# A graph network in fp32 on one core: the transposes of two node stages as plain products with the identity

## The chip, the cores and the metric

The kernel runs on one core of one Trainium2 chip, in one launch. The metric is the device time of that launch in microseconds (us), as the median of several executions. "The profiled execution" is a single one that was taken with the hardware profiler; all rows below come from it.

## The reference

The input is a graph of 6250 nodes (256 features each, fp32) and 100000 edges, sorted by `dst`. Two layers follow one another, each behind a layer norm and a ReLU and each added to its input:

```
h = relu(layernorm(x))
x = x + attention(h, Wq, bq, Wk, bk, Wv, bv, src, dst)      # softmax per dst, summed per dst
h = relu(layernorm(x))
x = x + hyperbolic(h, edge_weight, src, dst, att_w1, att_w2, mlp_w1, mlp_w2)
```

In the second layer each edge needs two projections of its end nodes, `share * (h @ att_w1[0:256])` and `share * (h @ att_w1[256:512])`, where `share` is a number per node (its norm through an arcosh). The edge messages are summed per `src`. At the end each node does

```
agg = (h * weight_sum - message_sum) / 100
mlp = silu(agg @ mlp_w1 + mlp_b1) @ mlp_w2 + mlp_b2
out = x + expmap(self_term + mlp)
```

Everything is fp32.

## The kernel before

Nodes are cut into 50 blocks of 127 rows, and five groups of ten blocks make a round each (`RB = 10`, `ROUNDS = 5`, `HALF = 5`). The program is a row of stages with a barrier between them: sorting of the edges with the q, k, v products in it, the attention over edges (L1984 and others), the **stage between the layers** (`mid_stage`, L1028), the messages over edges (L2468 and others) and the **last stage** (`fin_stage`, L1365). A stage writes out one instruction list per engine by hand; engines wait on each other through semaphores, and no scheduler reorders anything. The change touches only `mid_stage` and `fin_stage`.

A product on TensorE (PE) contracts over partitions, so a block of nodes x features must be turned (features x nodes) before it can be multiplied by a weight matrix. A helper `turn` does this: two transposes of 128 x 128 into PSUM for a block of 127 x 256. ScalarE (ACT) then copies the turned block from PSUM into SBUF (`evacuate`), and PE multiplies it with the weights.

**`mid_stage`.** For group g, in order: ACT normalizes the ten blocks into `hm` (L1262), `turn(n)` turns block n (L1347), ACT copies it to `hT` (L1283), PE makes four products per block, two projections of two halves each (L1359, 128x256 out), VectorE (DVE) scales one projection into `tab_c` (`near_out`, L1219) and ACT the other into `bt` (`far_out`, L1294). PE's list is: for n in 0..49, wait for `hT` of block n and for `near_out` and `far_out` of block n - 2, four products of block n, then `turn(n + 2)`. So PE runs two blocks ahead in turning. `near_out` and `far_out` of a group's first block wait for `share` of that group (`share_in`), which DVE works out in a chain of small instructions after the group before is finished (`node_terms`, `grow`, `settle`), with ACT's square roots and logarithm in between. DVE also does two large instructions of the next group between the `near_out`s: `new_x` (ahead of block 2) and `means` (L1144, ahead of block 4). ACT follows the last `far_out` of a group with the last squares of the next norm (L1273) and two copies of turned blocks.

**`fin_stage`.** PE's list is one loop over p:

```
for p in range(NB + 6):
    turn(p)                 # y -> pt -> hT,  waits xc_in: p // HALF + 1
    project(p - 1)          # hT -> p1, bias + 2 products, then ACT silu
    turn(p - 4)             # silu(p1) -> pt -> sT
    project(p - 5)          # sT -> p2, bias + 2 products
```

`turn` is L1707 in both places, the bias product in bf16 L1711, the others L1713. DVE's list is a loop over n: `aggregate(n + 10)` makes a new `y` for PE (L1496; after each five, L1502 releases PE's `xc_in`), `support(n)` takes PE's second result for block n (L1527), and at n = 11, 21, 31, 41, 51 (`chain_of`) comes `angles`, a chain of some thirty small instructions with square root and exponentials on ACT, and `residual` (L1582). ACT's loop runs five steps ahead of DVE's: the copies of the turned blocks (L1623), silu (L1630), squares (L1636), scaling (L1647).

Each fp32 product of PE stands in the profile as two pairs of a weight load (PEld) and a matmul; I call one of them a half product. A transpose stands there as one pair.

Of the kernel before, what the change touches and what calls it, by code (L numbers as in the profile page):

```python
# [15 lines left out]
P = 128  # L16
# [1011 lines left out]
def mid_stage(nc, m):  # L1028

    with Stage(nc, "mid") as ctx:  # L1030
# [6 lines left out]
        hm = sb("hm", [P, 2, RB, XB])  # L1037
# [8 lines left out]
        pt = pb("pt", [P, 2, 512])  # L1046
# [14 lines left out]
        with nc.Block() as block:  # L1061
# [272 lines left out]
            @block.tensor  # L1334
            def _(pe):
                T = nc.tensor
                pe.wait_ge(w_in, 48)
                pe.wait_ge(cleared, 1)

                def turn(n):  # L1340

                    g, b = divmod(n, RB)
                    pe.wait_ge(normed, n + 1)
                    if n >= 2:
                        pe.wait_ge(evac, n - 1)
                    for c in range(2):
                        last = T.transpose(pt[:, n % 2, c * P:(c + 1) * P], hm[:, g % 2, b, c * P:(c + 1) * P], m.ident[:, :])  # L1347
                    last.then_inc(turned, 1)

                turn(0)  # L1350
                turn(1)
                for n in range(NB):
                    pe.wait_ge(evac, n + 1)
                    if n >= 2:
                        pe.wait_ge(c_out, n - 1)
                        pe.wait_ge(b_out, n - 1)
                    for s in range(2):
                        for c in range(2):
                            last = T.matmul(pj[:, 2 * (n % 2) + s, 0:DIM], hT[:, n % 4, c, :], wts[:, s, c, :], start=(c == 0), stop=(c == 1))  # L1359
                    last.then_inc(proj, 1)  # L1360
                    if n + 2 < NB:
                        turn(n + 2)


def fin_stage(nc, m):  # L1365

    with Stage(nc, "fin") as ctx:
# [15 lines left out]
        pt = pb("pt", [P, 4, 512])  # L1383
# [28 lines left out]
        with nc.Block() as block:  # L1412
# [284 lines left out]
            @block.tensor  # L1697
            def _(pe):
                T = nc.tensor
                pe.wait_ge(made, 4)  # L1700
                pe.wait_ge(bias_in, 16)

                def turn(n, rows, pt_half, turned, evac):
                    if n >= 2:
                        pe.wait_ge(evac, n - 1)
                    for c in range(2):
                        last = T.transpose(pt[:, 2 * pt_half + n % 2, c * P:(c + 1) * P], rows[:, c * P:(c + 1) * P], m.ident[:, :])  # L1707
                    last.then_inc(turned, 1)

                def project(n, bank, hT_, layer, proj):  # L1710
                    T.matmul(bank, ones3[:, :], bias[:, layer * DIM:(layer + 1) * DIM], start=True, stop=False)  # L1711
                    for c in range(2):
                        last = T.matmul(bank, hT_[:, n % 4, c, :], wts[:, layer, c, :], start=False, stop=(c == 1))  # L1713
                    last.then_inc(proj, 1)

                for p in range(NB + 6):
                    if p < NB:
                        pe.wait_ge(xc_in, p // HALF + 1)
                        turn(p, y[:, p], 0, turned1, evac1)
                    n = p - 1  # L1720
                    if 0 <= n < NB:
                        pe.wait_ge(evac1, n + 1)
                        if n >= 4:
                            pe.wait_ge(silu_in, (n - 4) // 2 + 1)
                        project(n, p1[:, (n // 2) % 2, (n % 2) * DIM:(n % 2 + 1) * DIM], hT, 0, proj1)
                    n = p - 4
                    if 0 <= n < NB:
                        pe.wait_ge(silu_in, n // 2 + 1)
                        turn(n, sl[:, n % 4], 1, turned2, evac2)
                    n = p - 5  # L1730
                    if 0 <= n < NB:
                        pe.wait_ge(evac2, n + 1)
                        if n >= 2:
                            pe.wait_ge(o_in, n - 1)
                        project(n, p2[:, n % 2, 0:DIM], sT, 1, proj2)
# [1066 lines left out]
```

## Time and profile before

| | |
|---|---|
| median of 3 runs | 4397.48 us (4384.08, 4397.48, 4400.19) |
| the profiled execution: its own time | 4393.03 us |
| its span, first to last instruction | 4390.9 us |
| PE busy in the span | 3112.1 us (71%), 12662 matmuls |
| DVE, ACT, POOL busy | 3425.3 (78%), 2219.6 (51%), 1963.6 us (45%) |
| mean granted clock of PE | 0.854 of full speed |

A granted clock of 1.00 is PE's upper level of 2.4 GHz, one of 0.50 the lower of 1.2 GHz. Times in rows are in us from the start of the span unless marked ns. A busy share over the whole span mixes stages with different limits, so the stages are read one by one below. "[3.62 <-DVE low L1502]" behind an instruction means that its engine had been idle for 3.62 us and that line 1502 of DVE released it. Recorded matmuls overlap in time, so the pace of PE is read from the starts of its instructions, not from their durations.

### The profile page before, as it was taken

To read this page: it belongs to the slowest core of one execution; us is meant where nothing else is said; L and a number is where in the kernel's file an instruction comes from. 1 tells how busy PE (TensorE), PEld (TensorE's weight loads), DVE (VectorE), ACT (ScalarE), POOL (GpSimd) and SP (SyncE) were. 2 spreads that over 40 slices of the span, in tenths; PEclk is the share of its full clock that TensorE was granted. 3 is DMA by queue.
4 is the path that set the end of the run, shared out by engine and by line. 5 is a ranking of instruction groups with operands and counts; after the bars stand their busy time and mean duration, and the time that the engine had idled before them with its cause. 6 is when DMAs were issued, how large, how long until landed. Compare 5 with 4: busy or idle time off the path is not lost. (4 is left out here: it accounts for less than half of the span.)

```text
span 4390.9 us, 55730 instructions
## 1 busy us (share of the span) xinstructions
PE 3112.1 (71%) x12662; PEld 2485.7 (57%) x12662; DVE 3425.3 (78%) x9147; ACT 2219.6 (51%) x5988; POOL 1963.6 (45%) x2404
## 2 busy tenths in 40 slices
PE   3534443776676667666764769889898988998865
PEld 2434332555555545454553657777777777777754
DVE  8999995777777767777776558888888888888877
ACT  3245541443444434434444646666665666666557
POOL 1000003555565555555550066666666666666400
PEclk9777776888888878888887989999999999999988
DMA  2111005666666555566654466565555555665361
GB/s 62 36 52 36 13 24 163 181 186 185 182 200 187 177 176 182 176 185 187 195 170 125 120 181 165 163 164 163 162 164 165 162 164 160 167 163 164 100 126 57
DMA packets 295232, 635.64 MB, mean 145 GB/s; under 512 B 78196, under 2 KB 147122, under 8 KB 294656
## 3 DMA queue, kind: packets, MB, share of 16 engines
q0 software_dynamic: 141312, 463.96, 37.0%
q1 hardware_dynamic: 153602, 168.11, 13.6%
q8 instruction: 117, 1.92, 0.2%
q14 instruction: 201, 1.65, 0.1%
HBM read 587.26 MB, written 44.65 MB: 144 GB/s over the span
## 5 line engine op out<-in xcount | busy, mean ns | idle before, releaser
L2375 POOL DMA_INDIRECT area<-d_xr,col x880 | 897.4, 1020 | 729.6 <-DVE area L2612 279.0
L1938 POOL DMA_INDIRECT low<-d_qv,col x516 | 523.2, 1014 | 423.1 <-DVE at_pv L2108 245.9
L2468 PE MATMUL ms_near_a<-low,ms_hotT 128*128 x1760 | 561.9, 402 | 130.1 <-DVE area L2581 79.2
L1984 PE MATMUL at_out<-at_pv,at_hot 128*128 128x264 f32 x1760 | 583.6, 463 | 43.9 <-DVE area L2150 34.4
L1964 PE MATMUL at_kx<-area,tab_c 128*128 x1760 | 531.3, 432 | 32.7 <-ACT tab_c L2038 27.6
L2469 PE MATMUL ms_near_c<-tab_c,ms_hotT 128*128 x1760 | 554.1, 398 | 0.0
L1938 POOL DMA_INDIRECT tab_c<-d_qv,col x352 | 355.4, 1010 | 267.1 <-DVE at_pv L2108 163.3
L2468 PEld LDWEIGHTS ms_near_a<-low,ms_hotT 128*128 128x128 f32 x1760 | 341.6, 198 | 213.7 <-issue 163.9
L1964 PEld LDWEIGHTS at_kx<-area,tab_c 128*128 128x128 f32 x1760 | 388.0, 223 | 118.6 <-issue 41.3
L1984 PEld LDWEIGHTS at_out<-at_pv,at_hot 128*128 128x128 f32 x1760 | 374.1, 226 | 124.5 <-issue 36.7
L2488 PE MATMUL ms_out<-ms_more,ms_hot 128*128 128x257 f32 x1408 | 378.7, 393 | 65.4 <-DVE ms_hot L2602 53.9
L2150 DVE SCALAR_TENSOR_TENSOR area<-area,at_keep,at_out 128x264 f32 x440 | 212.7, 484 | 249.8 <-remote 144.7
L2578 DVE TENSOR_TENSOR ms_more<-area,ms_near_a 128x514 f32<-128x514 f32 x352 | 240.0, 682 | 197.6 <-DMA by_src_rec<-sort_wr 118.4
L2510 ACT COPY area<-area 128x2 f32<-128x2 f32 x440 | 82.3, 187 | 612.3 <-DVE area L2581 504.6
L2469 PEld LDWEIGHTS ms_near_c<-tab_c,ms_hotT 128*128 128x128 f32 x1760 | 351.9, 200 | 56.3
L2059 ACT ACTIVATE at_pw<-at_ps 128x128 f32<-128x128 f32 x55 | 15.3, 278 | 717.0 <-PE at_ps L2011 463.3
L2488 PEld LDWEIGHTS ms_out<-ms_more,ms_hot 128*128 128x128 f32 x1408 | 270.1, 195 | 127.0 <-issue 80.0
L2612 DVE CUSTOM_DVE_ANT_0 area<-area 128x256 f32<-128x256 f32 x880 | 337.8, 421 | 4.9 <-ACT area L2523 4.8
L2535 ACT ACTIVATE ms_junk<-ms_more 128x255 bf16<-128x255 f32 x704 | 282.2, 402 | 9.0
L2602 DVE TENSOR_SCALAR ms_hot<-ramp,col,area 128x128 f32<-128x128 f32 x880 | 266.1, 354 | 5.5 <-PE ms_out L2488 1.1
L2048 ACT ACTIVATE at_hot<-ramp,col 128x128 f32<-128x128 f32 x880 | 267.4, 386 | 4.0 <-PE at_out L1984 4.0
L2471 PE MATMUL ms_near_c<-area,ident 128*128 128x256 f32 x880 | 267.7, 386 | 0.0
(362 smaller groups left out, 6629.8 us busy)
## 6 DMA issues: line engine op xcount, KB each, us to landing
tab_c<-by_dst_marks SPq DMA_DIRECT2D x110, 512.0 KB
ms_near_no<-by_src_near SPq DMA_DIRECT2D x110, 224.0 KB
area<-d_xr,col POOLq DMA_INDIRECT x880
d_qv<-low SPq DMA_DIRECT2D x10, 1120.0 KB, 5.0
low<-d_qv,col POOLq DMA_INDIRECT x528
d_xr<-mid_hm SPq DMA_DIRECT2D x5, 1128.8 KB, 5.7
tab_c<-d_qv,col POOLq DMA_INDIRECT x352
first_x<-in_x_dram SPq DMA_DIRECT2D x5, 1120.0 KB
```

What stands on the lines that cost most here:

```text
L1938: pool.indirect_dma_start(out=ring[t.slot][:, k, :], out_offset=None, in_=m.d_qv, in_offset=bass.IndirectOffsetOnAxis(ap=col[:, t.h, k, 0: ...
L1964: last = TE.matmul(kx[:, p, k * DIM:(k + 1) * DIM], hotT[:, t.h % 2, (SPAN * p + k) * P:(SPAN * p + k + 1) * P], m.keys[:, bass.ds(at, DIM ...
L1984: last = TE.matmul(out[:, p % 2, 0:AW], hot[:, t.h % 2, j, :], pv[:, t.h % 2, j].rearrange("p h d -> p (h d)"), start=(k == 0), stop=(k == ...
L2048: A.activation(hot[:, t.h % 2, k, :], m.ramp[:, :], ACT.Abs, scale=-1.0, bias=col[:, t.h, k, 1:2].bitcast(F32)).then_inc(far_rows, 1)
L2375: pool.indirect_dma_start(out=far_rows(t, p)[:, k, :], out_offset=None, in_=m.d_xr, in_offset=bass.IndirectOffsetOnAxis(ap=col[:, t.h, SPA ...
L2468: TE.matmul(near_a[:, (SPAN * p + k) % 4, 0:TW], rows, m.tab_a[:, bass.ds(at, TW)], start=True, stop=True)
L2469: last = TE.matmul(near_c[:, p % 2, k * DIM:(k + 1) * DIM], rows, m.tab_c[:, bass.ds(at, DIM)], start=True, stop=p % 2 == 0)
L2471: last = TE.matmul(near_c[:, p % 2, k * DIM:(k + 1) * DIM], m.ident[:, :], far_rows(t, p)[:, k, XB:XW], start=False, stop=True)
L2488: last = TE.matmul(out[:, p % 2, 0:TW], hot[:, j, :], dd[t.slot][:, j, 0:TW], start=(k == 0), stop=(k == SPAN - 1))
L2535: AC.activation(junk[:, k, 1:DIM], dd[t.slot][:, SPAN * p + k, 1:DIM], ACT.Square, accum_out=SQ[:, t.wslot, at:at + 1]).then_inc(squared, 1)
L2602: V.tensor_scalar(hot[:, k, :], m.ramp[:, :], col[:, t.h, k, 1:2].bitcast(F32), cs[:, t.wslot, at:at + 1], ALU.is_equal, ALU.mult).then_in ...
L2612: V.tensor_tensor_reduce(out=row, in0=row, in1=r_aw2, scale=1.0, scalar=0.0, op0=ALU.mult, op1=ALU.add, accum_out=AL[:, t.wslot, k0 + k:k0 ...
```

## The change

`turn` in both stages calls `matmul` with the same two operands, the block and the identity, in place of `transpose`:

```diff
 # mid_stage, L1347
-    last = T.transpose(pt[:, n % 2, c * P:(c + 1) * P], hm[:, g % 2, b, c * P:(c + 1) * P], m.ident[:, :])
+    last = T.matmul(pt[:, n % 2, c * P:(c + 1) * P], hm[:, g % 2, b, c * P:(c + 1) * P], m.ident[:, :], start=True, stop=True)
 # fin_stage, L1707
-    last = T.transpose(pt[:, 2 * pt_half + n % 2, c * P:(c + 1) * P], rows[:, c * P:(c + 1) * P], m.ident[:, :])
+    last = T.matmul(pt[:, 2 * pt_half + n % 2, c * P:(c + 1) * P], rows[:, c * P:(c + 1) * P], m.ident[:, :], start=True, stop=True)
```

The block is the stationary operand and the identity the moving one in both forms, all in fp32. No instruction changes its place on any engine, no wait is added or removed, and the transposes of the other stages stay. The call in `mid_stage` is made for 50 blocks, the one in `fin_stage` for 2 x 50, each with two transposes: 150 pairs of transposes in all.

## Rows read from the trace of the kernel before

**Rows 1.** Windows of the two stages: us, busy time (instructions) by engine, PEclk, DMA, GB/s.
```profile
2340.00:2530.00 190.00, 111.26 (x500) 92.06 (x500) 109.85 (x311) 113.75 (x285) 1.91 (x2) 0.81 0.51 141
4180.00:4391.00 211.00, 132.68 (x704) 109.06 (x704) 151.34 (x528) 136.25 (x422) 0.00 (x0) 0.84 0.43 95
```
**Rows 2.** Windows of nine dense stretches, five in `mid_stage`, four in `fin_stage`; first busy column is PE.
```profile
2386.00:2410.00 24.00, 21.73 (x100) 18.10 (x100) 15.57 (x46) 19.20 (x55) 0.00 (x0) 0.93 0.58 164
2417.00:2443.00 26.00, 23.27 (x100) 19.14 (x100) 15.99 (x47) 19.71 (x55) 0.00 (x0) 0.87 0.56 153
2449.00:2475.00 26.00, 22.36 (x100) 18.54 (x100) 16.53 (x51) 20.41 (x56) 0.00 (x0) 0.90 0.36 107
2478.00:2498.00 20.00, 19.34 (x88) 16.27 (x89) 8.41 (x36) 13.02 (x31) 0.00 (x0) 0.91 0.22 62
2502.00:2519.00 17.00, 15.41 (x76) 13.11 (x76) 4.22 (x9) 6.51 (x18) 0.00 (x0) 1.00 0.22 61
4203.00:4242.00 39.00, 38.31 (x212) 32.55 (x213) 26.63 (x97) 21.66 (x62) 0.00 (x0) 0.93 1.13 222
4252.00:4273.00 21.00, 20.13 (x109) 17.06 (x110) 16.59 (x59) 15.43 (x54) 0.00 (x0) 0.92 0.02 5
4286.00:4307.00 21.00, 20.03 (x108) 17.09 (x109) 16.50 (x58) 14.95 (x53) 0.00 (x0) 0.89 0.01 1
4321.00:4342.00 21.00, 20.81 (x112) 17.78 (x113) 14.57 (x51) 15.04 (x52) 0.00 (x0) 0.91 0.00 1
```
**Rows 3.** Waits in the two stages: engine, line, releaser, us in total, times, longest.
```profile
DVE tab_c L1219 <- PE mid_pj L1359: 38.7, 26, 3.8
...
DVE low L1527 <- PE fin_p L1713: 27.2, 30, 5.2
```
**Rows 4.** Timeline of PE in `mid_stage`, one block: start, us, line, tiles, count, wait ahead.
```profile
2391.68 0.38 PE L1347 MATMUL mid_pt<-ident,mid_hm 128*128 128x128 f32 x2
2391.90 1.89 PE L1359 MATMUL mid_pj<-mid_wts,mid_hT 128*128 128x256 f32 x8
2393.63 0.38 PE L1347 MATMUL mid_pt<-ident,mid_hm 128*128 128x128 f32 x2
```
**Rows 5.** Timeline of PE in `mid_stage`: a round's start, and a gap inside it.
```profile
2417.42 3.78 PE L1359 MATMUL mid_pj<-mid_wts,mid_hT 128*128 128x256 f32 x8 [7.62 <-ACT mid_hT L1283]
...
2428.12 0.38 PE L1347 MATMUL mid_pt<-ident,mid_hm 128*128 128x128 f32 x2
2428.58 1.97 PE L1359 MATMUL mid_pj<-mid_wts,mid_hT 128*128 128x256 f32 x8
```
**Rows 6.** Timeline of PE in `fin_stage`: one step p, and the start of a later stretch.
```profile
4230.60 0.38 PE L1707 MATMUL fin_pt<-ident,low 128*128 128x128 f32 x2
...
4230.92 1.03 PE L1713 MATMUL fin_p<-fin_wts,fin_hT 128*128 128x256 f32 x4
...
4232.98 0.38 PE L1707 MATMUL fin_pt<-ident,low 128*128 128x128 f32 x2
...
4286.97 0.69 PE L1707 MATMUL fin_pt<-ident,low 128*128 128x128 f32 x2 [3.62 <-DVE low L1502]
```
**Rows 7.** Plain fp32 products of 128 x 128 by 128 in the sort: durations (min/median/max), timelines.
```profile
L854 PE MATMUL sort_pw<-sort_part_i,ones x28: 278/421/582, 236.1 to 698.6; 128*128 128x128 f32 x28
...
695.69 3.36 PE L854 MATMUL sort_pw<-sort_part_i,ones 128*128 128x128 f32 x14 [5.68 <-DVEq L723]
...
695.69 3.06 PEld L854 LDWEIGHTS sort_pw<-sort_part_i,ones 128*128 128x128 f32 x14 [6.15 <-DVEq L723]
```
**Rows 8.** Timelines of PEld and PE in `fin_stage`: weight loads of plain products, and the matmuls behind.
```profile
4216.49 0.73 PEld L1713 LDWEIGHTS fin_p<-fin_wts,fin_hT 128*128 128x128 f32 x4
...
4216.60 1.03 PE L1713 MATMUL fin_p<-fin_wts,fin_hT 128*128 128x256 f32 x4
```
**Rows 9.** Timeline of PE in the sort: 24 transposes, the first eight and the last eight.
```profile
714.19 1.97 PE L866 MATMUL sort_pk<-ident,sort_part 128*128 128x128 f32 x8 [10.85 <-DVEq L759]
...
717.31 1.04 PE L866 MATMUL qkv_pj<-ident,late_got 128*128 128x128 f32 x8
```

## The prediction

> **What bounds the kernel now.** I first cut the span at the two stages that the change touches: some 190 us and 211 us, PE busy for 111 and 133 us of them [rows 1]. That share is no answer, since both stages alternate between dense PE work and chains of small DVE and ACT instructions. So the timeline of PE came next. It shows nine dense stretches, 215 us together, in which PE is busy for 201 us while DVE and ACT are busy for 135 and 146 us [rows 2]. The waits say the same from the other side: DVE waits for PE's projections 26 times in the first stage and 30 times in the last [rows 3]. In these stretches PE sets the pace, and time added to PE there is time added to the kernel. Between them PE waits, for example 7.62 us ahead of block 2 of a group [rows 5] or 3.62 us ahead of the last stage's next ten blocks [rows 6]; there DVE and ACT set the pace, and longer turning is hidden.
>
> **What a pair of turns costs now.** At full clock a block of `mid_stage` takes 1.95 us of PE, from the turn at 2391.68 to the next at 2393.63: 0.22 us for two transposes (2391.68 to 2391.90) and 1.73 us for eight half products of 256 columns, 0.216 us each [rows 4]. A step p of `fin_stage` takes 2.38 us and holds two pairs of transposes [rows 6].
>
> **What a pair costs after.** The change removes 300 transposes and puts 300 fp32 products of 128 columns in their place, each of two halves: 600 weight loads and 600 matmuls. A half of 256 columns goes by in 0.216 us [rows 4], so one of 128 columns should take 0.108, and a pair of products (four halves) 0.43 us. The trace has such products once, in the sort, at the lower clock: 14 halves in 3.06 us of loads and 3.36 us of matmuls, 0.22 to 0.24 us each [rows 7], so 0.11 to 0.12 at full clock. A pair then takes 0.43 to 0.48 us where it took 0.22. **I take 0.215 us more per pair**; 0.26 is the upper end. The lower end is the same 0.21, as nothing in the rows lets a half of 128 columns go by faster than half of one of 256. The loads are the other bound: four of them take 0.73 us at full clock, 0.18 each, and if the halves had to go at that pace a pair would cost 0.73 us, 0.51 more. I do not take that, because the matmul behind the first of these loads starts 0.11 us after the load does [rows 8], and because the loads of the sort kept the matmuls' pace [rows 7].
>
> **How many pairs lie on the path: `mid_stage`.** PE's list is product(n), turn(n + 2). A round's chain starts when `share` is ready: ACT copies block 2, PE starts product(2) [rows 5], and the next chain of DVE and ACT needs product(9) of the group. Between these two starts lie turn(4) to turn(10), seven pairs; turn(2), turn(3) and turn(11) lie in the wait. That holds for the first four groups; in the last there are no blocks behind, so turn(4) to turn(9), six pairs. In all 34 pairs, 34 x 0.215 = 7.3 us. From this goes what is hidden: in the first three groups PE has a gap of 0.24 us ahead of product(6) (2428.12 + 0.22 to 2428.58 [rows 5]), as DVE's `means` makes `near_out(4)` late. `means` follows product(3), so it moves by one pair only while PE moves by four; the gap closes, 3 x 0.24 = 0.7 us. **Mid: +6.6 us.** ACT, the next busiest, has 19 to 20 us of work in these 24 to 26 us [rows 2] and stays behind PE.
>
> **`fin_stage`.** `angles` at n = 11 needs `support(11)` and that project(11) at p = 16. PE runs through p = 0..16 without a wait on the way (38.31 of 39 us busy [rows 2]): 17 first turns and 13 second turns, 30 pairs. At n = 21, 31, 41 the stretch begins with turn(20), turn(30), turn(40), released by L1502 [rows 6], and the chain needs p = 26, 36, 46: seven steps of two pairs, 14 pairs, three times. The steps p = 27 to 29 lie beside DVE's chain, where PE idles anyway: their cover is its waits, 3.62 us in the last of them [rows 6], against 3 x 0.43 = 1.3 us of new work. The tail behind the last chain is paced by ACT, except for the one turn that ends ahead of the last blocks at the lower clock; I add one pair at that clock, 0.43 us. So (30 + 42) x 0.215 + 0.4 = **15.9 us**.
>
> **The clock.** Each stretch but one begins at the lower clock. I count every pair at its price at full clock: what is put into a slow start pushes other work out of it, if the slow start lasts as long as before. If it does not, two pairs in each of eight stretches cost double, 8 x 2 x 0.215 = 3.4 us more; that goes into the range. Do transposes raise the clock at all? In the sort, behind 10.85 us of idle time, 24 transposes run alone, and the first eight take 1.97 us, the last eight 1.04 [rows 9]: the clock went from the lower to the upper level while PE did nothing else. The Trainium skill says otherwise: by "TensorE: Matmul & The Clock Gate", Part 4: PE-mode transpose, a transpose does not count as PE activity for the clock. By that rule products in their place would end each slow start sooner, and the sum would be some 19 us instead of 22.5. This trace contradicts it, and I stay with the row.
>
> The sum is 6.6 + 15.9 = 22.5 us on the profiled execution, 4393.0 + 22.5 = 4415.5, **4416 us**. That execution lies 4.5 us below the median shown and the three runs spread over 16 us, so against the median it would be 18.5 us slower, 0.4%. A measurement of this kernel can tell about 0.5%, 22 us, from no change: my forecast is slower by an amount at that edge.
>
> **Rivals.**
> - *The weight loads set the pace.* Product halves of 128 columns leave each load only 0.108 us, where loads of plain products span 0.18 us each at full clock. From the point where loads no longer hide under the matmul ahead, a pair costs 0.51 us more: 106 x 0.51 + 1 = 55 us, 4448 us, slower beyond doubt. Against it: rows 7 and 8. 6%.
> - *Not slower: the clock stays up through the waits.* More PE work ahead of and in the waits could keep the upper level until the next stretch. At the granted clocks of the nine stretches, (1 - clock) x 2 x width is 36 us at the lower level [rows 2], which costs 18 us; without it the sum is +4 us, 4397 us. It decides where the granted clock of the last microsecond ahead of a stretch is 1.00. Against it: the added pairs come at the beginning of a wait, and the idle time right ahead of the stretch (3.62 us, 7.62 us) stays as long. 4%.
> - *Products end the slow starts sooner.* If the transposes in a slow start delay the rise by their own length, two pairs of 0.43 us at the lower clock in eight stretches are 6.9 us at half speed, so 3.4 us are won back: +19, 4412 us. This is what the page's rule would do; rows 9 speak against it. 10%.
> - *The change costs nothing:* the product with the identity is built as the same single pair as a transpose, or the stretches have slack that I do not see. 4393 us. For it, only that the operands are the same; against it, that every fp32 product of this program stands in the trace as two halves. 5%.
>
> **How the numbers follow.** The forecast has 75%. Its own ends are 4412 (another run's start of the clock) and 4424 (0.26 us per pair gives +27, and 3.4 us for the slow starts gives +31). Runs scatter by some 8 us to either side, so the range is 4404 to 4430 us; it takes in the third rival and leaves out the first, the second and the fourth, 15%, and some of the scatter. Slower by over 0.5% means above 4419.5: nearly half of the forecast (0.34), all of the first rival (0.06) and a little of the third, 0.42. Faster by over 0.5% would need a gain that no row shows, 0.03. The rest, 0.55, is within 0.5%.
>
> **What would show it.** In the profile after, L1347 has 200 matmuls in place of 100 and L1707 400 in place of 200, with as many weight loads. In dense parts the block of `mid_stage` takes 2.16 us where it took 1.95 and the step of `fin_stage` 2.81 where it took 2.38; four halves of a turn begin 0.108 us apart. The first stage grows by some 6 to 7 us, the last by some 16, and nothing else moves. The waits of 7.62 and 3.62 us stay, and the small gap ahead of product(6) is gone. Halves 0.18 us apart would mean the first rival; a clock of 1.00 right ahead of the stretches the second; stretches whose slow starts are each shorter by half a microsecond or more the third; 100 matmuls at L1347 the fourth. The prediction is wrong if the stages grow as said while the time does not, or if the dense parts keep 1.95 and 2.38 us.

## The result and the profile after

The changed kernel takes 4413.64 us (median of 30 runs) where the kernel before takes 4390.77 (30 runs beside them): ratio 1.0051, 95% interval 1.0035 to 1.0067, or 22.4 us by the ratio (15 to 29) and 22.9 between the medians. The prediction said 4416 us, 18.5 to 22.5 us slower, at the edge of the half per cent that can be told from no change. There it is. All times and ratios here are of runs in the fast state; one run, of the kernel with each transpose twice, was in the slow one and is left out.

First the page of the changed kernel, its span and the line of PE, then its view by tile of the two turns (durations as min/median/max, then first and last start):

```profile
span 4422.7 us, 56330 instructions
...
PE 3160.9 (71%) x12962; PEld 2539.8 (57%) x12962; DVE 3426.8 (77%) x9147; ACT 2222.2 (50%) x5988; POOL 1969.7 (45%) x2404
```
```profile
L1347 PE MATMUL mid_pt<-ident,mid_hm x200: 272/275/553, 2366.4 to 2527.4; 128*128 128x128 f32 x100
...
L1707 PE MATMUL fin_pt<-ident,low x200: 272/275/582, 4220.0 to 4378.6; 128*128 128x128 f32 x100
L1707 PE MATMUL fin_pt<-ident,fin_sl x200: 272/275/422, 4227.9 to 4391.0; 128*128 128x128 f32 x100
```

There are 300 matmuls and 300 weight loads more than before: each of the 300 transposes was one pair of load and matmul, each product is two. That alone disposes of the form of the last rival in which the product is built like a transpose.

Now the timeline of PE in `mid_stage`, a round's start and a dense part behind it, which answers to [rows 4, 5]:

```profile
2425.13 3.50 PE L1359 MATMUL mid_pj<-mid_wts,mid_hT 128*128 128x256 f32 x8 [7.17 <-ACT mid_hT L1283]
...
2432.82 0.61 PE L1347 MATMUL mid_pt<-ident,mid_hm 128*128 128x128 f32 x4
2433.26 1.89 PE L1359 MATMUL mid_pj<-mid_wts,mid_hT 128*128 128x256 f32 x8
2434.99 0.61 PE L1347 MATMUL mid_pt<-ident,mid_hm 128*128 128x128 f32 x4
2435.43 1.89 PE L1359 MATMUL mid_pj<-mid_wts,mid_hT 128*128 128x256 f32 x8
```

The products of a block start 0.44 us behind its turn (2432.82 to 2433.26), where it was 0.22, and still take 1.73 us; a block takes 2.17 us. Four halves in 0.44 us are 0.11 us each. The last two lines are the place of the gap ahead of product(6) (the product at 2425.13 is product(2) of the group): 0.44 us from the turn to the product, which is a turn's own length, so the gap of 0.24 us is gone. The wait ahead of the round is 7.17 us, not 7.62.

The weight loads of one of these turns, from the timeline of PEld:

```profile
2432.60 0.63 PEld L1347 LDWEIGHTS mid_pt<-ident,mid_hm 128*128 128x128 f32 x4
...
2433.15 1.60 PEld L1359 LDWEIGHTS mid_pj<-mid_wts,mid_hT 128*128 128x128 f32 x8
```

Four loads and the next group's first start within 0.55 us. Each is recorded with some 0.19 us, and behind the first they start 0.11 us apart, so they lie over one another, and they don't set the pace. In `fin_stage` (timeline of PE, to hold against [rows 6]) a step goes from 4251.09 to 4253.93, 2.84 us where it took 2.38, 0.23 us per pair; the wait ahead of a later stretch is the same 3.62 us:

```profile
4251.09 0.61 PE L1707 MATMUL fin_pt<-ident,low 128*128 128x128 f32 x4
...
4252.51 0.61 PE L1707 MATMUL fin_pt<-ident,fin_sl 128*128 128x128 f32 x4
...
4253.93 0.61 PE L1707 MATMUL fin_pt<-ident,low 128*128 128x128 f32 x4
...
4312.29 1.22 PE L1707 MATMUL fin_pt<-ident,low 128*128 128x128 f32 x4 [3.62 <-DVE low L1502]
```

Last the waits in the two stages (total, times, longest), where [rows 3] had 38.7 and 27.2 us:

```profile
DVE tab_c L1219 <- PE mid_pj L1359: 46.8, 29, 3.9
...
DVE low L1527 <- PE fin_p L1713: 42.2, 36, 6.2
```

DVE waits 8.1 us longer for PE in the first stage and 15.0 in the last: the lost time stands in the same two waits that showed PE as the bound.

**A ruler with less scatter.** Runs of one kernel lie tens of us apart (before: 4354 to 4410 us). So I also take each stage's own length in each profile, from the first start of its turns to the last start of its products (the views of the tiles `mid_pt`, `mid_pj`, `fin_pt`, `fin_p`; 0.1 us). Before: 2361.5 to 2517.6 = 156.1 us, and 4203.6 to 4362.2 = 158.6. After: 2366.4 to 2530.8 = 164.4 (**+8.3**), and 4220.0 to 4394.1 = 174.1 (**+15.5**), together +23.8. The last stage can also be read stretch by stretch, from the first turn of a stretch to that of the next, and at the end to the last product: 49.2, 34.1, 34.2 and 41.0 us before, 55.2, 37.1, 37.3 and 44.5 after, so +6.0, +3.0, +3.1 and +3.5, where the prediction's pairs say 6.5, 3.0, 3.0 and 3.4. The profiled span grew by 31.8 us; the other 8 lie outside the two stages, and one run cannot tell them from scatter.

### The profile page after: what moved, and what is told of

Same layout as the page of the kernel before. It is cut to its first block and busy times, and to the rows that moved or that the text cites. A ratio compares the mean times of both kernels' runs of the same rounds, so it can differ in the third digit from the quotient of the medians.

```text
span 4422.7 us, 56330 instructions
## 1 busy us (share of the span) xinstructions
PE 3160.9 (71%) x12962; PEld 2539.8 (57%) x12962; DVE 3426.8 (77%) x9147; ACT 2222.2 (50%) x5988; POOL 1969.7 (45%) x2404
## 3 DMA queue, kind: packets, MB, share of 16 engines
q8 instruction: 119, 1.95, 0.2%
```

## The experiments

My theory was the prediction's: 0.22 us more of PE for each pair, paid by the 106 pairs on the path. Rivals: every pair costs its share wherever it lies; products change the clock; what costs is more work of any kind, or the form of the instruction. They ran in three sessions, each with runs of the kernel before beside them on the same chip: one stage at a time and the selected pairs (before: 4388.65 us, 31 runs), the doubled turns and the first two with spare work (4311.55 us, 29 runs), the last two (4394.65 us, 15 runs). A time is held only against before in its own session; a stage whose lines are untouched keeps its length (156.0 us against 156.1, 158.8 against 158.6), and the kernel with spare products has first stages of 149.4 us in both of its sessions, so stages are compared across sessions, though each length is of one profile. In the last four rows the length of the last stage takes in the time by which its first turn starts late (see the clock).

| kernel | time, us | ratio, 95% interval | first stage | last stage | both, against before |
|---|---|---|---|---|---|
| before | | | 156.1 | 158.6 | |
| the change | 4413.64 | 1.0051 (1.0035 to 1.0067) | 164.4 | 174.1 | +23.8 |
| products in the first stage | 4396.63 | 1.0026 (1.0001 to 1.0050) | 161.7 | 158.8 | +5.8 |
| products in the last stage | 4402.65 | 1.0044 (1.0022 to 1.0067) | 156.0 | 174.7 | +16.0 |
| products in the waits | 4390.49 | 1.0008 (0.9981 to 1.0035) | 156.1 | 158.8 | +0.2 |
| products on the path | 4418.85 | 1.0086 (1.0057 to 1.0116) | 164.2 | 176.0 | +25.5 |
| each transpose twice | 4328.19 | 1.0036 (1.0006 to 1.0065) | 162.8 | 174.6 | +22.7 |
| each product twice | 4378.95 | 1.0156 (1.0108 to 1.0203) | 175.2 | 205.0 | +65.5 |
| spare products, transposes | 4292.34 | 0.9957 (0.9932 to 0.9983) | 149.4 | 152.8 | -12.5 |
| spare products, the change | 4313.27 | 1.0002 (0.9979 to 1.0025) | 155.2 | 169.7 | +10.2 |
| spare transposes, transposes | 4381.15 | 0.9967 (0.9941 to 0.9993) | 149.9 | 152.8 | -12.0 |
| spare products, transposes, again | 4376.87 | 0.9963 (0.9937 to 0.9989) | 149.4 | 154.1 | -11.2 |

**One stage at a time.** Of the diff, only the line L1347 or only the line L1707.

> Products in the stage between the layers alone. The profile after shows a block of that stage at 2.17 us for 1.95, 0.227 us more per pair. Theory (PE's dense stretches set the pace, waits hide the rest): 34 pairs on the path x 0.227 less the closed gap 0.7 = +7.0 us on the whole, and the stretch from the first turn to the last product of that stage 160 us for 152.8; the last stage keeps 2.38 us per step. Rival (the added PE time counts evenly, 22.9 us over 150 pairs): 50 x 0.153 = +7.6 us. The two are not told apart by this run alone, only with e5 and e6; a rival by which the products of the last stage do all the harm says 0.

> Products in the last stage alone. Theory: 72 pairs on the path x 0.227 + 0.45 for the tail = +16.8 us on the whole, a step of 2.84 us for 2.38, the stage between the layers unchanged at 152.8 us from its first turn to its last product. Even rival: 100 x 0.153 = +15.3 us. With e1 the two must add up to the whole change, 23 us; a sum that is clearly smaller or larger would mean that the stages act on each other.

Each stage grows where its own line was changed, by 5.6 and 16.1 us, and the other stays within 0.2 us. Together that is 21.8 us where the whole change has 23.8; what the clock does with the difference is said further down. The intervals of the times (0.4 to 22 us, and 10 to 29) hold the expected 7.0 and 16.8. The 152.8 us of both expectations is not the length from the first turn to the last product: that is 156.1, and 152.7 is the length to the last turn.

**The pairs in the waits, and the others.** In the first of the two kernels only the pairs that the prediction called hidden are products, in the second only the ones it called on the path:

```diff
 # mid_stage; hidden blocks: the product, the others: the transpose (second kernel: the other way round)
+    if b in (1, 2, 3) or n == 0:
+        last = T.matmul(pt[:, n % 2, c * P:(c + 1) * P], ..., start=True, stop=True)
+    else:
         last = T.transpose(pt[:, n % 2, c * P:(c + 1) * P], ...)
 # fin_stage, the same with
+    if n + 4 * pt_half > 16 and (n + 4 * pt_half) % 10 > 6 or pt_half and n > 46:
```

> Products only for the 43 pairs that by my count lie beside DVE's and ACT's chains: turns 1 to 3 of each ten blocks (and turn 0) between the layers, and the turns of steps 17 to 19, 27 to 29, 37 to 39, 47 to 49 and the last three in the last stage; transposes for the other 107. Theory: no change, 0 +- 1 us, apart from scatter. Even rival: 43 x 0.153 = +6.6 us.

> The counterpart of e5: products only for the 107 pairs that by my count lie on the path, transposes for the other 43. Theory: the whole cost of the change, 34 x 0.227 - 0.7 + 72 x 0.227 + 0.45 = +23.8 us. Even rival: 107 x 0.153 = +16.4 us.

Hidden pairs cost 0.2 us in the stages, and the pairs on the path cost all of it, +25.5. The times of the first kernel (-8 to +15 us) cannot tell 0 from the even price of 6.6; the stages can. By the times, an even price (16.4 us, ratio 1.0037) lies below the interval of the second kernel. So does my own 23.8 us, by a hair: the interval begins at 25.0. The stages' own lengths put it at 25.5, and 1.7 us of that is the clock: the fifth stretch, at 1.00 before and after the change, starts at the lower level in this profile, behind a wait of 2.20 us, as long as before. Without it they say 23.8. The window of 8 us from its start:

```profile
2505.39:2513.39 8.00, 8.00 (x34) 7.00 (x35) 0.97 (x2) 2.25 (x6) 0.00 (x0) 0.79 0.10 24
```

**More of the same.** Each transpose, or each product, is issued twice:

```diff
+    for _ in range(2):
         last = T.transpose(...)     # second kernel: T.matmul(..., start=True, stop=True)
```

> The kernel before with every transpose of the two stages made twice into the same place. A pair then takes 4 x 0.108 = 0.43 us of PE, as a pair of products does (0.44), but PE does only transposes in it. Theory (what counts is the time on PE): 106 x 0.217 - 0.7 + 0.4 = +22.7 us, the same as the change to 1 us. Rival after the rule that transposes do not count as PE activity for the clock: the slow starts are not ended by them, so each of eight slow starts lasts longer by the two doubled pairs in it, 8 x 0.43 = 3.4 us more than the change, +27 us, and the clock of the nine dense stretches lower than in the changed kernel.

> The changed kernel with every product of a turn made twice into the same place: a pair takes 0.89 us, 0.672 more than before. Theory: 34 x 0.672 - 0.7 + 72 x 0.672 + 0.9 = +71 us, a block of the stage between the layers 2.62 us, a step of the last stage 3.73 us; a little more (up to +76) if the waits no longer cover the hidden pairs everywhere. If no cover were left at all, 150 x 0.672 = +101 us. If the weight loads paced the products, a half would begin more than 0.11 us after the one before, and the block take over 2.7 us.

The timeline of PE in `mid_stage` with each transpose twice:

```profile
2316.94 0.60 PE L1348 MATMUL mid_pt<-ident,mid_hm 128*128 128x128 f32 x4
2317.38 1.89 PE L1360 MATMUL mid_pj<-mid_wts,mid_hT 128*128 128x256 f32 x8
2319.10 0.60 PE L1348 MATMUL mid_pt<-ident,mid_hm 128*128 128x128 f32 x4
```

and with each product twice, in `mid_stage` and `fin_stage`:

```profile
2352.54 1.05 PE L1348 MATMUL mid_pt<-ident,mid_hm 128*128 128x128 f32 x8
2353.43 1.89 PE L1360 MATMUL mid_pj<-mid_wts,mid_hT 128*128 128x256 f32 x8
2355.16 1.05 PE L1348 MATMUL mid_pt<-ident,mid_hm 128*128 128x128 f32 x8
...
4210.08 1.05 PE L1709 MATMUL fin_pt<-ident,low 128*128 128x128 f32 x8
...
4213.81 1.05 PE L1709 MATMUL fin_pt<-ident,low 128*128 128x128 f32 x8
```

Two transposes take as long as one product: the block is 2.16 us (2316.94 to 2319.10), and the stages grow by 22.7 us against the change's 23.8. So what costs is the number of pairs of load and matmul that PE issues, not their form. With eight halves a turn takes 0.89 us (2352.54 to 2353.43), again 0.11 each, the block 2.62 us and the step 3.73, as 1.95 + 3 x 0.225 and 2.38 + 6 x 0.225 say. The last stage grows by 46.4 us, three times 15.5. The first grows by 19.1, less than three times 8.3. Together that is 65.5 us where I had expected 71; the windows of the clock below show most of the difference.

**The clock.** The rival in which more work keeps the clock up was tried by filling the waits with work whose result nobody reads. In `mid_stage` it goes to a PSUM tile of its own, in `fin_stage` to columns of `pt` that nothing else uses:

```diff
 # mid_stage, ahead of PE's wait for hT of block n
+    for _ in range({2: 9, 12: 15, 22: 15, 32: 7}.get(n, 0)):
+        T.matmul(spare[:, 0:DIM], wts[:, 0, 0, 0:P], wts[:, 0, 1, :], start=True, stop=True)
 # fin_stage, ahead of PE's wait for xc_in
+    for _ in range({0: 10, 20: 6, 30: 6, 40: 6}.get(p, 0)):
+        T.matmul(pt[:, 0, 2 * P:4 * P], wts[:, 0, 0, 0:P], wts[:, 0, 1, :], start=True, stop=True)
```

It was put into the kernel before and into the changed one.

> The kernel before, with spare products of two weights tiles into an unread part of PSUM placed in PE's long waits ahead of seven of the dense stretches and ahead of the last stage's first turn; each batch is a little shorter than the wait. If idle time ahead of a stretch is what lowers the clock, the stretches start at the upper level: the nine stretches hold 36 us at the lower level by their granted clocks, so up to 18 us are won; I expect -12 us (-6 to -16), as one slow start (the tail) stays and a batch begins slowly itself. If slow starts cost nothing on the path, or the clock falls in spite of the spare products, 0; if the batches end late, slower.

> The same spare products in the changed kernel. Theory: the price of the products is a matter of pairs, not of the clock, so the difference to e7 is the change's own price at full clock, +23 us; against the kernel before +11 us. If a good part of the change's price lay in the slow starts (pairs at the lower clock cost double), the difference to e7 would be some 3 us smaller.

Last, the same with transposes as the spare work, four for each spare product, beside the first of these kernels once more:

```diff
-    for _ in range({2: 9, 12: 15, 22: 15, 32: 7}.get(n, 0)):
-        T.matmul(spare[:, 0:DIM], wts[:, 0, 0, 0:P], wts[:, 0, 1, :], start=True, stop=True)
+    for _ in range({2: 9, 12: 15, 22: 15, 32: 7}.get(n, 0) * 4):
+        T.transpose(spare[:, 0:P], wts[:, 0, 0, 0:P], m.ident[:, :])
```

> The spare work in PE's waits is now transposes of the first weight tile, four in place of each spare product, so that they fill the same time at full clock; the kernel's own turns stay transposes. Theory (transposes raise and hold the clock as products do, as rows 9 show for the rise): the eight starts of stretches have a granted clock of 1.00 as with spare products, the first stage takes 149 us from its first turn to its last product and the last stage 152 (156.1 and 158.6 in the profile before), 14 us less together; ratio 0.9965, with anything from 0.994 to 0.998. Rival (a transpose does not count for the clock): the spare transposes run, the stretches begin at the lower clock as before, the stages keep 156 and 159 us, ratio 1.000.

> The kernel with spare products in the waits and transposes in the turns, once more, beside the run with spare transposes on the same chip. Theory: stages of 149 and 152 us, ratio 0.9965 (the 13.7 us that the stages' own times gave over 4390); from the earlier timing 0.9957. If its first ratio was luck, it comes back at 1.000. Spare transposes and spare products should agree within 0.1% of the time under the theory; under the rival of the run beside it, only this one gains.

Windows of 8 us from the start of each of eight stretches (all of [rows 2] but the fifth) give the granted clock; (1 - clock) x 2 x 8 us is the time at the lower level:

| kernel | granted clock in the eight windows | at the lower level, us |
|---|---|---|
| before | 0.81 0.61 0.73 0.79 0.68 0.79 0.77 0.77 | 32.8 |
| the change | 0.61 0.81 0.69 0.62 0.77 0.81 0.78 0.77 | 34.2 |
| products in the first stage | 1.00 0.66 0.62 0.80 0.66 0.79 0.76 0.77 | 31.0 |
| products in the last stage | 0.62 0.73 0.79 0.81 0.69 0.79 0.75 0.75 | 33.1 |
| products on the path | 0.82 0.70 0.64 0.81 0.67 0.79 0.74 0.75 | 33.3 |
| each transpose twice | 0.80 0.68 0.63 0.80 0.67 0.79 0.72 0.72 | 35.0 |
| each product twice | 1.00 0.82 0.68 0.81 0.64 1.00 0.79 0.79 | 23.5 |
| spare products or spare transposes, the turns transposes | 1.00 in all eight | 0 |
| spare products, the change | 1.00 in seven, 0.92 in the last | 1.3 |

Two of these windows in the changed kernel (us, busy time by engine, with PE first, then PEclk, DMA, GB/s):

```profile
2425.13:2433.13 8.00, 8.00 (x35) 6.96 (x36) 5.65 (x5) 6.27 (x15) 0.00 (x0) 0.81 0.50 124
...
4312.29:4320.29 8.00, 8.00 (x41) 7.22 (x42) 5.26 (x17) 4.52 (x17) 0.00 (x0) 0.78 0.01 2
```

The kernel with spare transposes: PE's timeline at the same two places, and the windows behind:

```profile
2383.51 6.71 PE L1355 MATMUL mid_spare<-ident,mid_wts 128*128 128x128 f32 x60
2391.28 1.99 PE L1362 MATMUL mid_pj<-mid_wts,mid_hT 128*128 128x256 f32 x8 [1.06 <-ACT mid_hT L1284]
...
4248.64 4.17 PE L1722 MATMUL fin_pt<-ident,fin_wts 128*128 128x128 f32 x24
4252.65 0.38 PE L1710 MATMUL fin_pt<-ident,low 128*128 128x128 f32 x2
```
```profile
2391.28:2399.28 8.00, 8.00 (x40) 6.80 (x40) 7.20 (x8) 7.55 (x19) 0.00 (x0) 1.00 0.49 122
...
4253.00:4261.00 8.00, 8.00 (x48) 6.89 (x47) 7.15 (x23) 7.11 (x27) 0.00 (x0) 1.00 0.00 0
```

Sixty transposes fill the wait of 7.6 us but for its last 1.06 us (in the last stage one batch runs right up to the turn), the clock stays at the upper level, and the first eight halves of the stretch take 1.99 us where they took 3.78 [rows 5]. Nothing but transposes ran on PE in that wait. Transposes also raise the clock: the 40 ahead of the last stage's first turn start behind 17.59 us of idle PE, and the granted clock under them reads 0.50, 0.71 and 1.00 in three steps of 2 us.

Two things that a length counted from the first turn and the eight windows leave out cost these kernels some of their gain. The batch ahead of the last stage's first turn ends late. With spare transposes DVE releases that turn at the first of these lines, and PE starts it at the second:

```profile
4170.69 0.17 DVE L1505 TENSOR_TENSOR low<-fin_row 128x5 f32<-128x5 f32 x1
4172.33 0.60 PE L1710 MATMUL fin_pt<-ident,low 128*128 128x128 f32 x4
```

That is 1.64 us, where it is 0.31 in the kernel before (4203.34 to 4203.65): the turn is 1.3 us late, and 1.2 and 2.2 us late in the two runs with spare products, 2.4 in the changed kernel with them. A length counted from that turn misses this, so the table adds it. And the fifth stretch, at 1.00 before, starts at the lower level in all three kernels with spare work and transposes in the turns: 0.79 over its first 8 us, 3.4 us at the lower level, 1.7 us lost. With spare transposes, where the kernel before took 1.99 us behind the same wait:

```profile
2469.55 3.65 PE L1362 MATMUL mid_pj<-mid_wts,mid_hT 128*128 128x256 f32 x8 [2.20 <-ACT mid_hT L1284]
```

Spare products and spare transposes agree: -11.2 and -12.0 us in the stages (-13.4 and -13.3 counted from the first turn, as the expectations do), 0.9963 and 0.9967 by the times. In the earlier run the kernel with spare products gained 19.2 us, more than the 6 to 16 that I had expected, but its stages say -12.5 and the interval (7 to 29 us) holds both.

The changed kernel with spare products is 1.7 us slower than before, where I had expected 11; the interval (-9 to +11) ends there, and its stages say +10.2. Against its twin with transposes it is 20.9 us slower by the medians and 22.7 by the stages, where the theory said 23 and a price that lies in the slow starts some 20. The medians cannot tell these apart; the stages lie at the theory. With the clock up in nearly all of the starts, the change costs about the same, so its price is not a matter of the slow starts.

## Why the prediction was right, by its steps, and where a step was off

- **The price of a pair.** Predicted 0.215 us, measured 0.22 to 0.23 (2.17 against 1.95 us for a block, 2.84 against 2.38 for a step). On 106 pairs the difference is 1 us or so. Half of a half product of 256 columns was the right row to take; rows 7, at the lower clock, would have served as well.
- **Which pairs pay.** Shown: the hidden ones cost 0.2 us together, the ones on the path the whole, and each stretch of the last stage grows by its own pairs. The 0.43 us put down for the tail fits the +3.5 of the last stretch; no run isolates it.
- **Size by stage.** Predicted 6.6 and 15.9 us, profiled 8.3 and 15.5. What is off is the clock: by the windows, the lower level took 17.0 us of the first stage's four starts before and 20.3 after, which costs 1.7 us, and 15.8 and 13.9 of the last stage's, -1.0. Without it the stages grow by 6.6 and 16.5. The starts change from run to run: the first stage's growth is 8.3, 5.6 and 8.1 us in the three kernels with products on its path, and the last stage's 15.5, 16.1 and 17.4. The same sum over the clock, with the fifth stretch of the kernel with products on the path taken in, makes of them 6.6 to 6.8 and 15.9 to 16.9.
- **Luck.** That 22.5 and the medians' 22.9 lie 0.4 us apart is luck, with an interval of 15 to 29. In the profile the clock's +1.7 and -1.0 happen to cancel for the most part; the prediction had no clock term in its sum, only in its range.
- **The waits.** I said that 7.62 and 3.62 us would stay. The 3.62 of [rows 6] does (the wait one round earlier went from 3.61 to 2.94); the first became 7.17, as the two turns that PE does at its beginning take 0.22 us longer each. That was hidden, as expected. The gap ahead of product(6) closed.
- **Rival: the weight loads set the pace** (4448 us). Fell: halves 0.11 us apart, with loads of 0.19 us that overlap. Its 0.18 us per load was a misreading of [rows 8]: those loads started 0.11, 0.22 and 0.22 us apart, at the pace of the matmuls beside them, and the span of 0.73 us ends with a whole load of 0.19.
- **Rival: the clock stays up through the waits.** Not in this change: its stretches start at the lower level as before. But the mechanism is real. With each product twice, the waits ahead of two stretches shrank to 1.87 and 1.37 us, their windows read 1.00, and 9 us less at the lower level give back some 5 us: most of the 5.5 us by which its stages fell short of the 71 expected. With products in the first stage alone, the first start reads 1.00 too, behind a wait of 2.98 us; with the whole change the same wait was 4.34 us and the start read 0.61.
- **Rival: products end a slow start sooner** (4412 us). Fell: it needed some 7 us less at the lower level, and the windows have 34.2 us with products, 35.0 with each transpose twice, 32.8 before. I had weighed it at 10%. The Trainium skill, "TensorE: Matmul & The Clock Gate", Part 4: PE-mode transpose, states that PE's full clock does not engage for transposes, since they do not count as busy time in the same way. The fp32 transposes of this case contradict it: alone they raised the clock behind 10.85 us of idle time [rows 9] and behind 17.59, and alone they held it through the 6.71 us of a batch.
- **Rival: no cost.** Fell: the 300 additional pairs rule out a product built as one pair, and the growth of the stages rules out slack in the stretches.

What stays open: the kernels with spare work win back 11.2 to 12.5 us of the 16.4 that 32.8 us at the lower level cost. The late first turn takes 1.2 to 2.2 and the fifth stretch 1.7; the 1.0 to 1.4 us left over were not traced. Why the fifth stretch starts at either level behind the same wait is open too.

## What to carry to other kernels

Where PE sets the pace, count pairs of weight load and matmul and price each by the columns that move: an fp32 transpose is one pair and the fp32 product with the identity two, so here the transpose is the cheaper turn, by 0.11 us per 128 x 128 block. The Trainium skill, "Perfetto Trace Analysis", Optimizing Tensor Performance, Transposes, says to use a transpose, and not a standard matmul, where a transpose is meant; this case agrees, as the product costs twice the time of the transpose (0.44 us for two in place of 0.22). Multiply only by the pairs between a release of PE and the last one that the next chain needs; the rest disappeared in waits here. And where PE starts each stretch at the lower clock behind a wait of some us, spare work in the wait, products or transposes, is worth 11 to 12.5 us here by the stages: with transposes in the turns it beat the kernel before by 0.3 to 0.4% in each of two sessions. It must end before the wait does, since a batch that ends late costs its lateness.

## What the runs showed of the hardware that I had not expected

Spare transposes hold the upper clock as well as spare products: 1.00 in all eight windows with either. And the duration that the trace records for a weight load was no measure of its pace: in the turns of this change, loads of 0.19 us each were issued every 0.11 us, and the matmuls kept that pace.
